# Banded attention: key and query loads spread over the key tiles and two DMA queues

**Profile.** The page is one execution under the profiler, slowest core; times in us unless marked ns, Lnnn a source line. Parts: engine busy times, 40 slices in busy tenths (PEclk is TensorE's granted clock), DMA queues, the critical chain, the costliest instruction groups (busy, mean ns, idle before and its releaser), DMA issues. The chain is left out here.

```text
span 2756.7 us, 45211 instructions
## 1 busy us (share of the span) xinstructions
PE 2313.4 (84%) x15128; PEld 1295.4 (47%) x15128; DVE 1831.5 (66%) x3165; ACT 1467.6 (53%) x2211; POOL 444.2 (16%) x647
## 2 busy tenths in 40 slices
PE   4677699999999999999999996899996844658788
PEld 2555233333333333333333331688885732434468
DVE  2554899999999999999999980233334633556536
ACT  2343177777777777777777775122222302434443
POOL 0000000000000000000000000233332002434445
PEclk9799599999999999999999998899998955666689
DMA  3777800401304022040220000342423986766355
GB/s 111 244 264 237 98 4 9 62 3 34 37 7 62 3 37 34 7 62 3 40 31 7 16 3 24 89 122 68 114 69 102 360 176 94 108 99 99 71 161 158
DMA packets 202936, 229.57 MB, mean 83 GB/s; under 512 B 71904, under 2 KB 142432, under 8 KB 197536
## 3 DMA queue, kind: packets, MB, share of 16 engines
q1 hardware_dynamic: 193216, 220.43, 35.3%
q0 software_dynamic: 5728, 5.00, 0.8%
q10 hardware_dynamic: 3840, 2.04, 0.6%
HBM read 129.28 MB, written 96.73 MB: 82 GB/s over the span
## 5 line engine op out<-in xcount | busy, mean ns | idle before, releaser
L930 DVE TENSOR_REDUCE a_maxes<-a_ps_a 128x2 f32<-128x1024 f32 x1024 | 1202.5, 1221 | 113.7 <-PE a_ps_a L1043 108.9
L994 ACT ACTIVATE a_prob<-a_ps_s 128x512 f32<-128x512 f32 (+1 forms) x1376 | 1036.0, 805 | 373.4 <-PE a_ps_s L1069 367.7
L1069 PE MATMUL a_ps_s<-a_Q,a_K 50*128 50x512 f32 x2048 | 594.4, 454 | 90.7 <-ACT a_prob L994 88.8
L1043 PE MATMUL a_ps_a<-a_K,a_Q 48*128 48x512 f32 x2048 | 552.0, 454 | 30.0 <-DMA a_Q<-s_halves 15.5
L1081 PE MATMUL a_ps_o<-a_prob,a_V 128*32 128x512 f32 x4096 | 549.8, 609 | 0.1
L1069 PEld LDWEIGHTS a_ps_s<-a_Q,a_K 50*128 50x128 f32 x2048 | 279.1, 185 | 510.1 <-ACT a_prob L994 459.7
L1043 PEld LDWEIGHTS a_ps_a<-a_K,a_Q 48*128 48x128 f32 x2048 | 246.0, 189 | 229.8 <-issue 103.5
L1356 DVE CUSTOM_DVE_ANT_0 a_scratch<-a_ps_a,k_mask 128x256 f32<-128x256 f32 (+1 forms) x512 | 179.6, 411 | 188.5 <-PE a_ps_a L1464 188.5
L1414 ACT ACTIVATE a_prob<-a_ps_s 128x512 f32<-128x512 f32 (+1 forms) x256 | 135.9, 582 | 271.1 <-PE a_ps_s L1496 268.7
L888 POOL DMA_DIRECT2D a_Q<-a_m_parts x128 | 64.5, 504 | 1288.3 <-DVE a_m_parts L922 1284.9
L1496 PE MATMUL a_ps_s<-a_Q,a_K 50*128 50x256 f32 (+1 forms) x512 | 124.8, 386 | 101.4 <-DMA a_Q<-a_m_parts 101.2
(11 more groups left out here) (175 smaller groups left out, 2352.8 us busy)
## 6 DMA issues: line engine op xcount, KB each, us to landing
s_halves<-p_parts SPq DMA_DIRECT2D x64, 512.0 KB, 5.0
a_K<-s_halves SPq DMA_DIRECT2D x84, 256.0 KB, 9.6
s_xT<-p_xT SPq DMA_DIRECT2D x64, 256.0 KB, 4.3
s_v<-p_v_out SPq DMA_DIRECT2D x64, 256.0 KB, 3.7
c_xT<-s_xT SPq DMA_DIRECT2D x64, 256.0 KB, 4.8
a_Q<-s_halves SPq DMA_DIRECT2D x186, 64.0 KB, 10.7
a_Q<-s_halves SPq DMA_DIRECT2D x42, 256.0 KB, 20.4
s_cT<-p_cT SPq DMA_DIRECT2D x32, 256.0 KB, 3.5
```

Source lines behind the costliest of these rows:

```text
L930: nc.vector.tensor_reduce(maxes[:, :, slot, qt, kc], ps_a[:, o:o + 2 * CH].rearrange("p (z k) -> p z k", z=2), AX.X, ALU.max).then_inc(a_d ...
L994: nc.scalar.activation(prob[:, ring:ring + len(t), :].rearrange("p r q -> p (r q)"), ps_s[:, bank:bank + len(t) * CH], ACT.Exp, scale=scal ...
L1043: last = nc.tensor.matmul(ps_a[:, o + side * CH:o + (side + 1) * CH], Q[rows, q0:q0 + P], K[rows, k0:k0 + CH], start=True, stop=True)
L1069: last = nc.tensor.matmul(ps_s[:, bank + x * CH:bank + (x + 1) * CH], K[rows, k0:k0 + P], Q[rows, q0:q0 + CH], start=True, stop=True)
```

**Starting point.**

| what | us |
|---|---|
| time, median of 3 runs (lowest to highest) | 2753.65 (2750.7 to 2755.76) |
| time of the profiled execution | 2758.34 |
| its span in the trace | 2756.7 |
| busy over the span: TensorE / VectorE / ScalarE / GpSimd | 2313.4 / 1831.5 / 1467.6 / 444.2 |
| in the banded attention (2226 to 2655): TensorE / VectorE / ScalarE / GpSimd | 271.7 / 210.9 / 153.0 / 153.1 |

**Task.**

```python
band = jnp.abs(idx[:, None] - idx[None, :]) <= WINDOW // 2      # WINDOW = 128, 16 heads of 16
scores = jnp.einsum('bhqd,bhkd->bhqk', q, k) * SCALE + mask
attn = jax.nn.softmax(scores, axis=-1)
out = jnp.einsum('bhqk,bhkd->bhqd', attn, v)
```

**Patch.** One load now covers one side, one piece of rows and K or Q. The lower side's loads go through SyncE's queue and the upper side's through ScalarE's. The loads of group g + 2 are issued one per queue and two steps of group g, in steps 2 to 12, and on SyncE's queue the stores of maxima and outputs stand between them. The values of group g + 1 are loaded at the end of group g's round, behind the sixth load. For group 0, the parts of K and Q that the first half needs come ahead of the rest on both queues.

```diff
@@ -1176,7 +1176,8 @@
     EARLY_Q = T // 2
     EARLY_K = EARLY_Q + P
     M_LOADS = 2 * PAIR * 2
-    LOADS = 2 * 2 * len(HALVES_ROWS)
+    PARTS = 2 * len(HALVES_ROWS)
+    LOADS = 2 * PARTS
 
     def window(t):
 
@@ -1260,26 +1261,33 @@
 
         block = ctx.enter_context(nc.Block())
 
-        def load_rows(eng, which, tile, g, t0, t1, done):
+        def load_rows(eng, side, which, tile, g, t0, t1, third, done):
 
             b, f0, base = g // NG2, (g % NG2) * G * C, (g % BUFS) * LONG
-            for side in range(2):
-                for row, k_part, q_part in HALVES_ROWS:
-                    r0 = side * SIDE + row
-                    dst = f32(tile[r0:r0 + C, base:base + LONG]).rearrange("c (s t) -> c s t", s=PAIR)
-                    src = S["halves"][which, b:b + 1, k_part if which else q_part, f0:f0 + G * C, t0:t1].rearrange(
-                        "o (s z c) t -> z c (o s) t", s=PAIR, z=2)[side]
-                    eng.dma_start(dst[:, :, t0:t1], src).then_inc(done, DMA)
+            row, k_part, q_part = third
+            r0 = side * SIDE + row
+            dst = f32(tile[r0:r0 + C, base:base + LONG]).rearrange("c (s t) -> c s t", s=PAIR)
+            src = S["halves"][which, b:b + 1, k_part if which else q_part, f0:f0 + G * C, t0:t1].rearrange(
+                "o (s z c) t -> z c (o s) t", s=PAIR, z=2)[side]
+            eng.dma_start(dst[:, :, t0:t1], src).then_inc(done, DMA)
+
+        def load_first(eng, side):
+            for which, tile, split in ((1, K, EARLY_K), (0, Q, EARLY_Q)):
+                for third in HALVES_ROWS:
+                    load_rows(eng, side, which, tile, 0, 0, split, third, kq_early)
+            for which, tile, split in ((1, K, EARLY_K), (0, Q, EARLY_Q)):
+                for third in HALVES_ROWS:
+                    load_rows(eng, side, which, tile, 0, split, T, third, kq_loaded[0])
+
+        def load_next(eng, side, g, k):
+            which, tile = (1, K) if k % 2 == 0 else (0, Q)
+            load_rows(eng, side, which, tile, g, 0, T, HALVES_ROWS[k // 2], kq_loaded[g % BUFS])
 
         def load_v(eng, g):
             eng.dma_start(V[:, g % 2], S["v"][g // NG2, g % NG2]).then_inc(v_loaded[g % 2], DMA)
 
         @block.sync
         def _(sp):
-            def load_group(g):
-                load_rows(sp, 1, K, g, 0, T, kq_loaded[g % BUFS])
-                load_rows(sp, 0, Q, g, 0, T, kq_loaded[g % BUFS])
-
             def store_maxima(h):
 
                 g, t0 = h // 2, (h % 2) * (T // 2)
@@ -1297,29 +1305,34 @@
                 sp.dma_start(S["att"][cc + 1:cc + 2].rearrange("o (a p) c -> p (o a) c", p=P),
                              o_out[:, cc % 2].rearrange("p a h c -> p a (h c)")).then_inc(o_stored[cc % 2], DMA)
 
-            load_rows(sp, 1, K, 0, 0, EARLY_K, kq_early)
-            load_rows(sp, 1, K, 0, EARLY_K, T, kq_loaded[0])
-            load_rows(sp, 0, Q, 0, EARLY_Q, T, kq_loaded[0])
+            def prefetch(g, k):
+                if g + 2 < NG:
+                    wait_apart(sp, s_ready, 2 * (KT * g + 2 * k + 2), passed)
+                    load_next(sp, 0, g + 2, k)
+
+            load_first(sp, 0)
             load_v(sp, 0)
             store_maxima(0)
-            load_group(1)
+            for k in range(PARTS):
+                load_next(sp, 0, 1, k)
             load_v(sp, 1)
             for g in range(NG):
-                if g + 2 < NG:
-                    if g > 0:
-                        wait_apart(sp, s_ready, 2 * KT * g, passed)
-                    load_group(g + 2)
+                if g > 0:
+                    store_output(NCH * g - 2)
+                prefetch(g, 0)
                 store_maxima(2 * g + 1)
                 if g > 0:
-                    store_output(NCH * g - 2)
                     store_output(NCH * g - 1)
-                    if g + 1 < NG:
-                        wait_apart(sp, pv_done, KT * g, passed)
-                        load_v(sp, g + 1)
+                for k in range(1, PARTS - 1):
+                    prefetch(g, k)
+                store_output(NCH * g)
                 if g + 1 < NG:
                     store_maxima(2 * g + 2)
-                store_output(NCH * g)
+                prefetch(g, PARTS - 1)
                 store_output(NCH * g + 1)
+                if 0 < g < NG - 1:
+                    wait_apart(sp, pv_done, KT * g, passed)
+                    load_v(sp, g + 1)
             store_output(NCH * NG - 2)
             store_output(NCH * NG - 1)
             for b in range(2):
@@ -1421,15 +1434,20 @@
                 nc.scalar.activation(oT[:, cc % 2], ps_o[:, (cc % 2) * CH:(cc % 2 + 1) * CH], ACT.Copy
                                      ).then_inc(oT_ready, 1)
 
-            load_rows(act, 0, Q, 0, 0, EARLY_Q, kq_early)
+            load_first(act, 1)
             for side in range(2):
                 for row in range(2):
                     r = side * SIDE + ROW_M0 + row
                     act.dma_start(f32(K[r:r + 1, :]), W["ones"][:, 0:BUFS * LONG // P]).then_inc(rows_set, DMA)
+            for k in range(PARTS):
+                load_next(act, 1, 1, k)
             for s in range(STEPS + LAG):
                 if s < STEPS:
                     exponential(s, 0)
                     exponential(s, 1)
+                    g, k = s // KT, s % KT // 2
+                    if s % 2 == 1 and k < PARTS and g + 2 < NG:
+                        load_next(act, 1, g + 2, k)
                 if s >= LAG:
                     for cc in ends_at(s - LAG):
                         copy_output(cc, s - LAG)
```

**Estimate beforehand.** TensorE paces the banded attention, transfers next: six groups at 36 us, two at 30 and 12 us of the first stop make 288 instead of 378 us; about 88 of 90 us kept gives 2666 us, 2625 to 2712 in 8 of 10.

**Effect.** The edit saved 2.9% of the run time.

| | before | after |
|---|---|---|
| time, median of the runs of this comparison, us | 2754.7 (2750.7 to 2766.91) | 2672.41 (2668.76 to 2689.76) |
| span of the profiled execution, us | 2756.7 | 2667.2 |
| second scores of the banded attention, first to last, us | 2265.4 to 2642.4 | 2276.4 to 2552.5 |

The ratio is 0.9706, with a 95% interval of 0.9654 to 0.9759: 82 us faster. The last second scores end 89.9 us earlier in the trace, as much as the whole span is shorter (89.5 us), so the difference lies in the banded attention. The two traced executions differ by 89.6 us (2758.34 and 2668.76 us); of the four runs of the kernel after, the traced one was the fastest, so the traces show some 7 us more than the medians.

A forecast was written before the change was run, and what follows sets the result against it.

The forecast's parts named there:

- The forecast that waits would go: Banded attention: TensorE's transfer waits, 101.2 us for maxima and 56.7 us for first keys and queries, shrink; gain 90 us.
- The price of a group: Banded attention: 16 steps at 2.17 us make 34.7 us; 36 us for each of six groups with loads, against 47.
- The last two groups: End of the banded attention: 30 us for each of the two groups without loads.
- The start: Group 0: group 1's upper half no longer waits behind the first maxima; the 24.4 us stop halves, 12 us left.
- The transfers are then the next limit: Banded attention after the change: loads at about 121 GB/s take 32 us a group, nearly TensorE's 34.7; some waits stay.
- The 261 us from which the 32 came: Banded attention: full transfer engines' time, SyncE's queue taking 59.3% of 440 us.
- The way to slower: Shared engines: maxima as late as now, values 18.3 us late in seven groups; adds 128 against 57 saved, about 2825; slower 0.07.

**Why the prediction was right, and where its sum was off.**

**The cause.** Before, each round put 3 MB of key and query loads on the transfer engines at once, and the small stores of maxima issued behind them held TensorE up for 11 to 20 us in each of six groups. The change lets one pair of loads go per two steps, with the stores between. With that pacing undone, each queue issuing its six loads of a group at once, and both queues and the rest of the change kept (but for the place of one output store), the kernel took 2761.34 us against 2751.74 us for the kernel before (ratio 1.0034, 1.0004 to 1.0064), and TensorE's waits for maxima after the start were 96.0 us, as against 100.1 us before and 23.3 us with the change. The pacing carries the gain.

**The forecast that waits would go: right.** The prediction took about 90 us from 157.9 us of TensorE's waits for transfers and came to 2666 us. The median fell by 82 us, to 2672.41 us. In the traces, whose spans differ by 89.5 us, the waits fell by 82.7 us; most of the rest is the same matmuls in 7.5 us less busy time.

**The price of a group: right in sum, partly by luck.** The prediction put 36 us on each of six groups with loads, 34.7 us of TensorE's work at half clock and a little over a microsecond of waiting. They took 218.5 us; without the 6.5 us of the stop for group 1 that is 35.3 us each, but as 31.7 us of work, at a mean granted clock of 0.70, and 3.6 us of idle time. The work was priced too high and the waiting too low, and the two errors nearly cancel. The last two groups took 57.6 us, where it had 60; its 30 us are less than its own price of the work, without a reason given, and the clock there was 0.79.

**The start: wrong.** The prediction left 12 us of the 24.4 us stop for group 1's keys and queries, since their upper half no longer waits behind the first maxima. That stop did fall, to 6.5 us, but the first maxima then landed behind those same loads and TensorE stood still 18.0 us before its first second scores, where it had waited 1.2 us. The two stops sum to 24.6 us, against 25.6 before. With ScalarE's loads of group 1 held back until the first maxima were stored, the stops were 3.1 and 23.8 us and the time 2670.5 us: the bytes are the same, and in either order one of the two waited for them. The 12 us of the sum stand in the trace as a first score 11.0 us later than before (2276.4 against 2265.4 us). From the first second scores to the last the stage took 276.1 us instead of the forecast 288, but these began 11.0 us later, so the end came out as forecast although the step was wrong. That is luck.

**"The transfers are then the next limit": not borne out.** The prediction set 32 us of transfers a group beside TensorE's 34.7 us and expected some waits to stay. Some did: 23.3 us for maxima after the start. But in the six groups with loads the transfer engines were 0.80 busy and TensorE 0.87, and what TensorE needed hung on its clock: a step took 2.16 us at 0.50, the level of 1.2 GHz, and 1.48 us in a stretch of 10 us granted 1.00, that of 2.4 GHz. In that stretch VectorE was busy 9.82 us, so at the higher level it is the nearest limit. (The 261 us from which the 32 came also hold loads of the next stage, eight of 256 KB among them.)

**The way to slower: half right.** It said that maxima would come as late as before since both queues share the engines, and values late by 18.3 us. The engines are indeed shared: a group's loads issued at once moved 119 GB/s through one queue and 118 GB/s through two, with the engines full in both. But paced, the stores found gaps, and values landed 6.5 us after issue instead of 17.2; TensorE's list of waits holds none for them.

**What wasn't foreseen: with pacing on one queue, part of the gain was missing.** With the pacing kept and all loads of the rounds on SyncE's queue the kernel took 2697.09 us (ratio 0.9799), and with all on ScalarE's 2697.55 us (0.978): by the ratios a quarter to a third of the gain was gone, though the interval of the second, 0.9739 to 0.982, overlaps that of the change, 0.9654 to 0.9759. The two traces lose it differently. On SyncE's queue the waits for maxima were as with the split, 25.9 us, and the same matmuls took 261.2 instead of 239.7 us at a granted clock of 0.64 instead of 0.72; on ScalarE's the clock was 0.70 and TensorE idled 48.3 instead of 27.0 us. The first loss isn't shown to be the queue's: at the same mean clock of 0.916 over the execution, a run with all loads on SyncE's queue took 2688.26 us and one of the changed kernel 2689.76 us. Why the clock was mostly lower in the first and the stores later in the second stays open. One figure may bear on the second: a pair of loads, 0.52 MB, needs 4.4 us at 119 GB/s (an estimate), two steps take 4.3 us at the lower clock level but about 3 us at the higher, so pairs paced by steps can still pile up. No run tested that.

The Trainium skill, page "DMA: Bandwidth & Descriptors", section "Rules for kernel authors", says that two transfers to disjoint halves of the partitions serialize, as both spray over all 16 engines. These runs agree on the rate: lower rows on one queue and upper rows on the other moved at 118 GB/s, all rows on one at 119.

**What to carry to other kernels.**

When a bulk prefetch and small stores that gate the compute use the same transfer engines, spread the prefetch over the steps in pieces (here 0.5 MB per two steps) and issue the stores between them. A second queue alone adds no rate where the engines are already full (118 against 119 GB/s here), and moving one store ahead of the bulk only handed the wait to the next small store: with the maxima moved ahead and the loads left whole, waits for maxima fell from 100.1 to 22.1 us, the output tile's store then held VectorE for 109.4 us, and the kernel was slower (ratio 1.0117). Count both stops when an early load is moved: ahead of the first store, it only changed which of the two waits (1.2 and 24.4 us before, 18.0 and 6.5 us after). And check a forecast by its terms: here too much work and too little waiting made the right sum.

**What the runs showed of the hardware.**

TensorE's clock differed between traces of the same work. From the arrival of group 1's keys and queries to the last second scores the grant was 0.64 before and 0.72 after, and the same 2453 recorded matmuls took 247.2 and 239.7 us. It isn't a simple effect of waiting less: the kernel with all loads on SyncE's queue idled as little (28.4 against 27.0 us) and was granted 0.64. Nor does the mean grant alone give the busy time, since it counts idle time too: that kernel's 0.64 went with 261.2 us, the 0.64 of the kernel before with 247.2 us.

Loads of 16 partitions by 8 KB rows moved at 119 GB/s with the transfer engines full, while in the same round of the kernel before three slices of 1 us behind them, in which the outputs and the values for all 128 partitions follow on the queue, reached 303 to 406 GB/s. The Trainium skill, page "SBUF — State Buffer", section "Door 1: The DMA port swizzle (why `[64,N]` ≈ `[32,N]`)", says that the rate depends on how many of 16 ports the partitions reach, and by its table 16 neighbouring partitions reach 4, and the matching 16 of the other half 4 others. The measured 119 GB/s lie a little above a quarter of that page's 436 GB/s, an estimate of 109 GB/s. No run here took the ports apart, so that they set the rate isn't shown.
